# Layer norm folded into centred weights, with x transposed kept in the accumulator's space

**Profiler page.** One profiled execution on the slowest core, in us unless ns is written; L12 is line 12 of the kernel. 1 busy time (PEld: TensorE's weight loads), 2 busy tenths in 40 slices (PEclk: granted clock), 3 DMA queues, 4 the chain that ended last, 5 costly groups with the idle time before them and its releaser, 6 DMA issues.

```text
span 1570.8 us, 20341 instructions
## 1 busy us (share of the span) xinstructions
PE 1102.0 (70%) x6619; PEld 636.2 (41%) x6619; DVE 841.4 (54%) x2081; ACT 710.1 (45%) x981; POOL 934.0 (59%) x976
## 2 busy tenths in 40 slices
PE   7666688777788778787556776777677678164663
PEld 6554344333333333343323444444444344043442
DVE  7455344454454444454346467766667676284442
ACT  5443466566566566565223343343333343021552
POOL 5342666666666666666667666666666666502554
PEclk9687889999999989988787677777767776585887
DMA  9671554455544455454455454454444454247541
GB/s 312 210 230 47 142 152 140 135 144 145 135 140 136 135 158 153 134 146 113 108 135 144 117 141 131 128 141 129 139 128 134 123 153 123 77 106 181 151 142 38
DMA packets 140203, 219.04 MB, mean 139 GB/s; under 512 B 23189, under 2 KB 108125, under 8 KB 140096
## 3 DMA queue, kind: packets, MB, share of 16 engines
q0 software_dynamic: 47344, 129.40, 28.5%
q1 hardware_dynamic: 92752, 88.32, 20.6%
HBM read 181.19 MB, written 38.41 MB: 140 GB/s over the span
## 4 chain that ended last, share of the span: by engine, by line
another core or an unknown queue 32%; PE 27%; DVE 20%; issue 13%; DMA 3%; ACT 1%; SPq 1%; DVEq 1%; POOL 0%; POOLq 0%; ACTq 0%
PE banks L1235 9%; DVE msg L1440 8%; PE banks L1317 3%; PE banks L1249 3%; PE banks L1258 2%; DMA node_work<-in_x 2%; DVE head_var L1466 2%; PE banks L869 1%; PE banks L858 1%; PE banks L403 1%; DVE acc L1460 1%; SPq L1078 1%; PE banks L385 1%; PE banks L883 1%
## 5 line engine op out<-in xcount | busy, mean ns | idle before, releaser
L1161 POOL DMA_INDIRECT msg<-y_dram,src_i x811 | 789.2, 973 | 472.0 <-issue 216.6
L1235 PE MATMUL banks<-w_edge,attr_sb 64*128 64x256 f32 x1680 | 303.8, 490 | 323.5 <-DVE msg L1440 269.6
L1440 DVE TENSOR_TENSOR msg<-msg,banks 128x1024 f32<-128x1024 f32 x210 | 255.9, 1218 | 394.8 <-remote 341.6
L1756 ACT ACTIVATE msg<-msg 128x1024 f32<-128x1024 f32 x210 | 221.9, 1057 | 413.4 <-DVE msg L1440 310.6
L1235 PEld LDWEIGHTS banks<-w_edge,attr_sb 64*128 64x128 f32 x1680 | 182.0, 229 | 422.7 <-DVE msg L1440 207.3
L1273 PE MATMUL banks<-node_rows 128*128 128x512 f32 x392 | 205.4, 645 | 3.6 <-issue 3.1
L1249 PE MATMUL banks<-msg,mask 128*32 128x256 f32 x1680 | 167.5, 475 | 0.6 <-issue 0.6
L1762 ACT COPY window<-banks 128x256 f32<-128x256 f32 x70 | 25.8, 369 | 201.0 <-remote 139.9
L1273 PEld LDWEIGHTS banks<-node_rows 128*128 128x128 f32 x392 | 75.1, 205 | 92.5 <-issue 80.1
L1317 PE MATMUL banks<-place_mask,node_work 128*128 128x256 f32 x276 | 81.4, 423 | 37.2 <-issue 21.7
L1756 ACT ACT_TABLE_LOAD x79 | 101.4, 1283 | 1.4
(11 more groups left out here) (203 smaller groups left out, 1364.1 us busy)
## 6 DMA issues: line engine op xcount, KB each, us to landing
attr_sb<-in_attr SPq DMA_DIRECT2D x140, 192.0 KB
msg<-y_dram,src_i POOLq DMA_INDIRECT x811
sorted_in<-empty_row SPq DMA_DIRECT2D x16, 650.0 KB
msg<-sorted_in SPq DMA_DIRECT2D x16, 520.0 KB
node_rows<-xt_dram SPq DMA_DIRECT2D x49, 128.0 KB
xt_dram<-node_work SPq DMA_DIRECT2D x12, 512.0 KB
y_dram<-msg SPq DMA_DIRECT2D x12, 512.0 KB
node_work<-xt_dram SPq DMA_DIRECT2D x15, 384.0 KB
```

The source lines that it names most:

```text
L1161: pool.indirect_dma_start(msg[:, c, g, :], None, y_dram, bass.IndirectOffsetOnAxis(ap=src_i[:, n * GROUPS + g:n * GROUPS + g + 1], axis=0) ...
L1235: ins = pe.matmul(banks[:, a, g * D:(g + 1) * D], attr_sb[rows, s % 2, k, g, :], w_edge[rows, :], start=True, stop=True)
L1440: dve.tensor_tensor(m, m, banks[:, 0:2, :], ALU.add).then_inc(msg_added, 1)
L1756: act.activation(msg[:, c, :, :], msg[:, c, :, :], ACT.Silu).then_inc(silu_done, 1)
```

**Old kernel.**

- time, median of 3 runs: 1567.37 us (1563.73 to 1574.1)
- profiled execution, its own time: 1572.56 us
- span of its profile: 1570.8 us
- mean granted clock of TensorE, share of full speed: 0.809
- busy: PE / DVE / ACT / POOL: 70% / 54% / 45% / 59%
- chain that ended last: another core or an unknown queue / PE / DVE / issue: 32% / 27% / 20% / 13%

**Task.**

```python
xn = layernorm(x)
msgs = silu(concat([xn[src], edge_attr]) @ W + b)
out = segment_sum(msgs, dst)
gnn = (out - mean(out)) * rsqrt(var(out) + 1e-3) * gamma + beta
q, k, v = split(xn @ Wqkv.T)                 # 8 heads of 64
k, v = inst_norm(k), inst_norm(v)            # over the 64 of a head
mix = (q @ (k.T @ v) / n) @ Wout.T + bout    # per head
x = x + gnn + mix
xf = layernorm(x)
e = argmax(xf @ router_w.T + router_b)       # 32 experts
x = x + relu(relu(xf @ W1[e] + b1[e]) @ W2[e] + b2[e])
```

**Change tried.** The first stage no longer normalizes x. Each weight that multiplies xn is centred over its input rows (its mean over them is subtracted), which takes the place of subtracting the mean of x; TensorE turns raw x, and the factor rstd is applied together with the bias. For keys and values the rstd of x enters through the epsilon of the head's norm, and for queries it is applied when the mix is added. x transposed of each node tile is written to its own place in `acc`, which is cleared later by ScalarE, after that tile's store; five of thirteen stores of xt run among those of y, eight behind them. y has a ring of twenty tiles, and its products six PSUM banks.

```diff
-XT_PARTS, Y_PARTS = 3, 3
+Y_PARTS = 5
@@ c_sum @@
+            dve.wait_ge(S.rows_biased, k + 1)
             for j in range(m):
-                tile = node_rows[:, bass.ds(n * CB + j, 1), 0:D]
-                ins = dve.scalar_tensor_tensor(out=tile, in0=tile, scalar=c_buf.rstd[:, j:j + 1], in1=region(j, m),
+                row_j = c_buf.x_rows[:, j:j + 1, :]
+                ins = dve.scalar_tensor_tensor(out=row_j, in0=region(j, m), scalar=x_rstd[:, bass.ds(n * CB + j, 1)], in1=row_j,
                                                op0=ALU.mult, op1=ALU.add)
             ins.then_inc(S.mix_read, 1)
             dve.wait_ge(S.mix_read, k + 1)
-            dve.wait_ge(S.rows_biased, k + 1)
-            rows = node_rows[:, bass.ds(n * CB, m), 0:D]
-            dve.tensor_tensor(rows, rows, c_buf.x_rows[:, 0:m, :], ALU.add).then_inc(S.rows_added, 1)
+            for j in range(m):
+                tile = node_rows[:, bass.ds(n * CB + j, 1), 0:D]
+                ins = dve.scalar_tensor_tensor(out=tile, in0=tile, scalar=c_buf.rstd[:, j:j + 1], in1=c_buf.x_rows[:, j:j + 1, :],
+                                               op0=ALU.mult, op1=ALU.add)
+            ins.then_inc(S.rows_added, 1)
@@ places @@
-            Y_RING, XN_RING, XT_RING = 12, 4, 12
+            Y_RING, XT_RING, Y_BANKS = 20, 16, 6
+            XT_FIRST, XT_EARLY = 5, 5
+            CLEAR_AT = NT + 8
             def x_of(t):
-                return x_all[:, t, :] if t < NT else acc[:, RAW_AT + t - NT, :]
+                return x_all[:, t, :] if t < NT else msg[:, (t - NT) // GROUPS, (t - NT) % GROUPS, :]
+            def xt_of(t):
+                return acc[:, t, :] if t < NT else node_work[:, (t - NT) % XT_RING, :]
@@ SyncE @@
-                    for m in range(STORES - 2):
-                        store_xt(m)
+                    for m in range(STORES):
                         store_y(m)
+                        if XT_FIRST <= m < XT_FIRST + XT_EARLY:
+                            store_xt(m - XT_FIRST)
...
-                    store_xt(STORES - 2)
-                    store_y(STORES - 2)
-                    store_y(STORES - 1)
-                    store_xt(STORES - 1)
-                    sp.wait_ge(xn_made, NT)
+                    sp.wait_ge(measured, NT)
+                    sp.wait_ge(turned, NT)
                     for part in range(Y_PARTS):
                         sp.wait_ge(y_stored[part], 16 * stores_of(part, Y_PARTS))
                     load(1)
                     (wkv is loaded)
+                    for m in range(XT_EARLY, STORES):
+                        store_xt(m)
                     (the other constants are loaded)
-                    for part in range(XT_PARTS):
-                        sp.wait_ge(xt_stored[part], 16 * stores_of(part, XT_PARTS))
                     for t in range(KV):
                         load_kv(t)
@@ TensorE @@
                     def turn(j):
-                        pe.wait_ge(xn_made, j + 1)
+                        (waits for the load of x or of the raw rows)
...
+                    pe.wait_ge(first_landed, 16 * 2)
                     pe.wait_ge(consts_made, 7)
+                    for k in range(KC):
+                        ins = pe.matmul(banks[:, 7, 0:D], ones[:, :], w_node[:, k, :], start=(k == 0), stop=(k == KC - 1))
+                    ins.then_inc(w_summed, 1)
                     turn(0)
+                    pe.wait_ge(w_centred, 1)
@@ TensorE, edge loop @@
+                        if n == 0:
+                            pe.wait_ge(wkv_landed, 16 * 2)
+                            for part in range(2):
+                                for k in range(KC):
+                                    ins = pe.matmul(banks[:, 2 + part, :], ones[:, :], wkv[:, k, part * INNER:(part + 1) * INNER],
+                                                    start=(k == 0), stop=(k == KC - 1))
+                            ins.then_inc(wkv_summed, 1)
@@ VectorE @@
-                    def add_bias(j):
+                    def scale_and_bias(j):
                         dve.wait_ge(y_summed, j + 1)
+                        (waits for rstd of j's group)
...
-                        dve.tensor_tensor(out_j, banks[:, 2 + j % 4, 0:D], b_rows, ALU.add).then_inc(y_made, 1)
-                    def clear_acc(lo, hi):
-                        dve.memset(acc[:, lo:hi, :], 0.0).then_inc(acc_cleared, 1)
+                        dve.scalar_tensor_tensor(out=out_j, in0=banks[:, 2 + j % Y_BANKS, 0:D], scalar=rstd[:, j:j + 1], in1=b_rows,
+                                                 op0=ALU.mult, op1=ALU.add).then_inc(y_made, 1)
+                    dve.wait_ge(w_summed, 1)
+                    dve.scalar_tensor_tensor(out=w_node[:, :, :], in0=banks[:, 7:8, 0:D].to_broadcast([P, KC, D]), scalar=-1.0 / D,
+                                             in1=w_node[:, :, :], op0=ALU.mult, op1=ALU.add).then_inc(w_centred, 1)
-                    dve.wait_ge(acc_cleared, 2 + CLEARED // 4 + NT + 1 - CLEARED)
                     def centre_weights(c):
...
+                            link(dve.scalar_tensor_tensor(out=w_k, in0=banks[:, 2:4, :], scalar=-1.0 / D, in1=w_k, op0=ALU.mult, op1=ALU.add))
...
+                        if n == CENTRE_QUERIES:
+                            centre_queries()
@@ ScalarE @@
-                    def normalize(j):
-                        act.wait_ge(scaled, group_of(j) + 1)
...
-                        act.activation(xn[:, j % XN_RING, :], x_of(j), ACT.Identity, bias=shift[:, j:j + 1],
-                                       scale=rstd[:, j:j + 1]).then_inc(xn_made, 1)
                     def copy_turned(j):
                         act.wait_ge(turned, j + 1)
-                        if j >= XT_RING:
-                            if j % STORE == 0 and j - XT_RING < NT:
-                                act.wait_ge(xt_stored[j // STORE % XT_PARTS], 16 * (j // XT_RING))
+                        if j >= NT + XT_RING:
                             act.wait_ge(y_summed, j + 1 - XT_RING)
-                        act.copy(xt[:, j % XT_RING, :], banks[:, j % 2, 0:D]).then_inc(xt_made, 1)
+                        act.copy(xt_of(j), banks[:, j % 2, 0:D]).then_inc(xt_made, 1)
+                    def clear_acc(m):
+                        lo, hi = m * STORE, min(m * STORE + STORE, NT)
+                        wait_xt_stored(act, m)
+                        act.wait_ge(y_summed, hi)
+                        hi = hi if hi < NT else NT + 1
+                        act.copy(acc[:, lo:hi, :], empty_row[:, None, 0:D].to_broadcast([P, hi - lo, D])).then_inc(acc_cleared, 1)
...
+                        if 0 <= j - CLEAR_AT < XT_EARLY:
+                            clear_acc(j - CLEAR_AT)
                     for n in range(NC):
                         silu(n)
+                        for m in range(XT_EARLY + 2 * n, min(XT_EARLY + 2 * n + 2, STORES)):
+                            clear_acc(m)
```

More of the change, by code:

```diff
@@ L132, in program @@
         block_f = sb("block_f", [P, NS])
-        row_node = sb("row_node", [P, NS])
         rel = sb("rel", [P, NS, TILES])
         place = sb("place", [P, NS])
+        x_rstd = sb("x_rstd", [P, NT])
+        head_eps = sb("head_eps", [P, NT])
         miss_sum = sb("miss_sum", [P, 2])
@@ L182, in program, with xt_part, wait_xt_stored @@
         consts_made = sem("consts_made")
-        xt_stored = [sem(f"xt_stored{part}") for part in range(XT_PARTS)]
-        y_stored = [sem(f"y_stored{part}") for part in range(Y_PARTS)]
-        N_CONSTS = 9
+        XT_PARTS = [(0, 5), (5, 7), (7, 9), (9, 11), (11, STORES)]
+        xt_stored = [sem(f"xt_stored{part}") for part in range(len(XT_PARTS))]
+        def xt_part(m):
+            return [lo <= m < hi for lo, hi in XT_PARTS].index(True)
+        def wait_xt_stored(engine, m):
+            lo, hi = XT_PARTS[xt_part(m)]
+            engine.wait_ge(xt_stored[xt_part(m)], 16 * (hi - lo))
+        y_stored = [sem(f"y_stored{part}") for part in range(Y_PARTS)]
+        N_CONSTS = 7
+        wkv_landed = sem("wkv_landed")
+        w_summed = sem("w_summed")
+        w_centred = sem("w_centred")
+        wkv_summed = sem("wkv_summed")
         def stores_of(part, parts):
@@ L253, in program @@
             owner_work = sb("owner_work", [P, SLOT_TILES])
+            assert NS <= SLOT_TILES
+            row_node = owner_work[:, 0:NS]
         c_buf = Buffers()
@@ L704, in scale_at @@
                 return lo - 3 if lo < NT else average_at(i) + 2
+            XT_FIRST, XT_EARLY = 5, 5
+            CLEAR_AT = NT + 8
+            assert XT_EARLY + 2 * QUADS >= STORES - 2
             def x_of(t):
-                return x_all[:, t, :] if t < NT else acc[:, RAW_AT + t - NT, :]
+                return x_all[:, t, :] if t < NT else msg[:, (t - NT) // GROUPS, (t - NT) % GROUPS, :]
+            def xt_of(t):
+                return acc[:, t, :] if t < NT else node_work[:, (t - NT) % XT_RING, :]
             def gathers_of(n):
@@ L751, in program @@
```

(100 more changed lines are left out.)

10 lines of the change are left out of this document (removed).

**Estimate beforehand.** The prediction took first-stage waits for stores of x transposed to lie on the chain that sets the end: 41 us gained, 5 given back, so 1567 becomes 1531 us, range 1512 to 1553 us.

**After the run.** Run time stayed within half a per cent, up by 0.4%.

The changed kernel took 1577.17 us (median of 28 runs, 1567.9 to 1590.37), the kernel before 1570.51 us (28 runs, 1561.72 to 1582.62): a ratio of 1.004, 95% interval 1.0023 to 1.0058. It became slightly slower where 36 us less was forecast.

A forecast was written before the change was run, and what follows sets the result against it.

The forecast's parts named there:

- the reading of the wait: First stage: copies of turned tiles wait for earlier x transposed to be stored, 40.7 us, which the change removes.
- the first stage loses most of its time beyond some 90 us to waiting: First stage: 69 tiles would end near 90 us, first edge product begins at 136.46 us; the difference is mostly waiting.
- fewer stores of x transposed in between would let y be stored earlier: First stage: less store traffic lets y be stored earlier than 95 us, where the first gather starts.
- Even a loop held by its gathers would gain 29 us or more: Edge loop: gathers wait 29.2 us for the first sum; that slack shrinks, gaining 29 us or more.
- The sum: Whole kernel: 41 us gained in the first stage, 5 given back, so 36 us less.
- because nothing else can start the edge loop: First stage: all of the 40.7 us of waits lies on the chain that sets the end.
- 5 us given back: Later batches: three single-tile operations replace one wide one, 0.3 us a batch, 5 us over sixteen if all on the path.
- The earlier item: Added work: centring of three weights, listed without a time of its own.
- The rival named in the prediction: ScalarE's clears delay its next activations, longer batches hold the last part; ends near 1585 us; slower by over 1%: chance 0.04.

The follow-up runs named there:

- the first four experiments: Kernel before without first-stage gathers: 0.9876; changed kernel likewise: 0.9833; changed kernel, first y gather held: 1.0004; changed kernel without key/value weight centring: 1.0008.
- the last two: Kernel before with the batches' sum in the new form: ratio 1.0022; changed kernel with the batches' sum in the old form: ratio 1.0028.

**Why the prediction was wrong.**

The step that failed is the reading of the wait: "the copy of the turned tile reuses one of twelve slots and has to wait until an earlier x transposed is stored", 32.2 + 8.5 = 40.7 us. The trace named the releaser "remote" or "issue", not a transfer of x transposed, and none of the 40.7 us was such a wait: the copy's own wait instruction for a store took 1.8 and 3.5 us at two other tiles, and 0.04 us or less the other eleven times. What stopped the first stage is that TensorE's semaphore increments arrive late while GpSimd issues gathers. In the kernel before, from 97 to 121 us, with 18 gathers issued, the recorded increments came a median of 9.05 us after the end of their matmul's row; from 60 to 90 us, with no gather, 0.01 us. Everything that waits for TensorE then stands still, and TensorE with it, since it waits for the copies. The Trainium skill says in Perfetto Trace Analysis, section Per-engine timelines, that the end of a matmul in a profile is an estimate and that the semaphore update comes after the write is acknowledged; these traces agree that the two can part, by up to 19.22 us in that stretch. Whether the increment itself is held or the matmul really ends late is not settled, though in the edge loop of the changed kernel five increments whose matmuls end from 212.13 to 216.54 us by their rows arrived within 0.30 us (218.27 to 218.57 us), which speaks for the first.

- The main cause of the measured outcome: the change removed waits that were hardly there, and the waits that were there stayed, since the gathers stayed. With plain loads in place of the first stage's raw gathers, and the gathers of y held until the stage had ended, the kernel before started its edge loop at 95.9 us in place of 136.5, with all stores and rings of x transposed as they were. The changed kernel with the same two edits started at 89.8 us, so the change is worth 6.1 us there, and 7.8 us in the kernels as they are (128.7 against 136.5 us). That the first stage loses most of its time beyond some 90 us to waiting was right; the cause of the waiting was not.
- That fewer stores of x transposed in between would let y be stored earlier was right in direction and small in size: the first gather starts at 90.7 us in place of 95.2.
- "Even a loop held by its gathers would gain 29 us or more", since the gathers had waited 29.2 us for the first sum: wrong, because that sum hardly came earlier. The wait became 32.4 us, and chunk 10's gather, the first that needs a slot freed by a sum, started at 148.2 us in place of 149.1. This 1.0 us is all that the two traces show the loop's gathers to have gained there.
- The sum took a us of the first stage for a us of the end, "because nothing else can start the edge loop". But the loop goes on at the pace of its gathers: even with the stalls gone, a loop that started 40.6 us earlier added chunk 25 only 22.1 us earlier, and the kernel took about 20 us less (ratio 0.9876).
- "5 us given back" came from an estimate of 0.3 us for the longer sum of a batch, which measured 0.48 us (2868 ns in place of 2383), 7.7 us over sixteen. The earlier item was put at no price of its own: the column sums of the key and value weights, 4.25 us on TensorE, with VectorE waiting for them, which put chunk 1 at 140.0 us (141.0 before) although chunk 0 was added 7.8 us earlier. At chunk 25 the two kernels are level (277.3 and 277.7 us).
- That the kernel then ends 0.4% slower is not explained by one part. Without the centring of the key and value weights the ratio to the kernel before was 1.0008 (0.9979 to 1.0036), with the old sum of a batch 1.0028 (1.0003 to 1.0052), and the new sum alone, put into the kernel before, gave 1.0022 (1.0 to 1.0045). The interval of each overlaps that of the changed kernel, 1.0023 to 1.0058, and all three values lie between no loss and all of it; which share is whose stays open.

The rival named in the prediction, that ScalarE's clears hold up the activations behind them, did not come about: the thirteen clears all ran between 94.3 and 151.6 us, and ScalarE did not sit idle before any of them. Its waits of 32.3 us stood at the copies of turned tiles.

**What to carry to other kernels.**

Before a wait is put down to a transfer, look whether the profile names that transfer as the releaser, and whether engines whose code has no such wait stand still at the same time; here VectorE's bias waited 36.1 us for "remote" in the same stage without any store of x transposed among its conditions. The names are inferred and can be wrong either way, so look at the row of the wait instruction itself where there is one. Where indirect gathers from GpSimd run beside a chain of short TensorE steps, as here, count on hand-overs from TensorE being microseconds late. Holding the gathers back until such a chain is done brought no gain that the runs show: with the gathers of y held until the first stage had ended, the changed kernel's edge loop started at 110.8 us in place of 128.7, but the ratio to the kernel before was 1.0004 (0.9974 to 1.0033). A microsecond won ahead of a loop that a ring of gathers paces is worth at most what reaches the first gather that waits for the ring.

**What the runs showed of the hardware that was not expected.**

TensorE's increments came a median of at least 2.21 us late, and some at least 6.39 us, over 200 to 400 us of the edge loop with 136 gathers issued, and the gathers go on through the whole loop, which holds most of the time. They came in bunches when GpSimd paused: after the last of eight gathers, which ended at 216.8 us by its row, five came from 218.27 to 218.57 us. Heavy traffic alone did not do it: in 12 to 30 us of the kernel before without gathers in its first stage, transfers moved 350 GB/s at a DMA share of 1.02, and the increments there were late by 0.01 us. Twenty plain loads of one tile each, issued by GpSimd in that kernel in place of the gathers, did not do it either. What in an indirect gather delays TensorE's increments was not tried. The same kernel took a median of 1570.51 us in the runs of the result, 1588.6 us on the chip of the first four experiments and 1586.49 us on that of the last two.
